# Causal and local attention on one core: next tile's key to VectorE, projections spread over tiles, rotation factors and masks moved

## The chip, the cores and the metric

One core of one Trainium2 chip. The metric is the device time of one execution in microseconds; before the change the median of three runs is 559.31 (558.82 to 559.9). All times below are microseconds unless marked ns. Engines: PE is TensorE, DVE VectorE, ACT ScalarE, POOL GpSimd, SP the engine that issues most DMAs.

## The reference

Input x is 2048 tokens of 128 numbers. First an attention block, then two layers of local attention with a gated feed-forward block, each of the two parts with a residual and a layer norm:

```
# part 1: one head of 128, rotary, each token sees itself, all before it, and ONE after it
scores = einsum(rot(x Wq), rot(x Wk)) / sqrt(128)
mask   = tril(ones(T, T), k=1)
x      = layernorm(x + softmax(where(mask, scores, -inf)) @ (x Wv))
# part 2, for each of 2 layers: 8 heads of 64, windows of 64 tokens, each window sees itself and the one before
h = shift_token(x)                      # second half of the features from the token before
q, k, v = split(h @ wqkv)
q, k = l2norm(q) * q_scale, l2norm(k) * k_scale
q, k = rotary_xpos(q, k)                # q*cos*s + half(q)*sin*s, k*cos/s + half(k)*sin/s
sim  = (8 q) k^T, masked where i < j or i > j + 64 or j == -1
x = x + softmax(sim) v @ wo
h = layernorm(shift_token(x)) * lg + lb
a, g = split(h @ w1 + b1);  x = x + (a * gelu(g)) @ w2 + b2
# at the end: x = layernorm(x_of_part_1 + x)
```

## The kernel before, in words

The 2048 tokens are 16 tiles of 128 (TILES) and four groups of 512 (GROUPS). Every engine has its own program, in one hand-written order, and waits on semaphores of the others; `after(engine, semaphore, n)` waits until the semaphore has reached n, where n is positive. PSUM has eight banks of 512 columns, and each stage divides them by hand.

**First stage.** x arrives by four DMAs as `x_tok`, which lives in the memory of the later rotation tables, `scaled`. PE transposes it (into `xt`), and `project1(j)` (L537, L543) makes queries, keys and values of a group in banks 4 to 7; VectorE applies the rotation (`rope1_chunk`), ScalarE and GpSimd split the result in a high and a low part (`qk_high`, `qk_low`). Groups 0 and 1 are projected ahead of the tiles, group 2 between tiles 3 and 4 and group 3 between tiles 7 and 8. Tile i of the queries: PE makes the scores against all keys up to one token beyond the tile (L559, mask added by L561 and L563 as products with an identity, banks 0 to 3), VectorE takes the row maximum (L1033) and the bias, ScalarE the exponential with its sum (L853), PE transposes the probabilities in lots of up to four blocks (L574), ScalarE or VectorE copies each lot out of PSUM (`save1`; L234 on VectorE), and PE multiplies with the values (L585). The single key beyond the tile is a lot of its own, `None`: PE transposes one column (L571), an engine copies the 1x128 result (L231), and PE adds a product of one row (L582) with `vx`, a copy of the first row of every value tile, which SP moves there by DMA on one partition. `residual1` on VectorE divides by the sum and adds x (L1042). At the end the tiles are normalised (L1064), transposed and saved as `x0` (L1069).

**Projections of a layer.** GpSimd splits the shifted input into high and low (`stage`, L397, L399), PE makes q, k, v of a tile (L648 to L650), ScalarE copies, squares and takes roots (L870 to L884), VectorE forms norms (L1128 to L1146), GpSimd scales q (L422, L424). Values go through `v_tmp` (L879) and a DMA of SP to `v_dram`. The rotation tables, four of 512 KB, are loaded by SP into `scaled` at the end of the first stage for layer 0, and at the end of layer 0's local attention for layer 1. GpSimd multiplies them by q_scale and k_scale, chunk by chunk of four tiles: `scale_cos` (L406) and two `scale_sin` (L414), the first chunk among the projections, the other three among the tiles of the local attention.

**Local attention.** One software pipeline over 16 tiles with two buffers. For tile t, per engine:

- PE: `scores(t)` (L694, 32 products of 64x64 into two banks), `keys_to_psum(t + 1)` (transposes L667 of the cosine part and L668 of the sine part, summed in PSUM), `values(t - 2)` (L717), `queries_to_psum(t + 1)`, `masks(t + 1)` (L683: two products of 512 columns that write the mask into the score banks, onto which the scores are then summed), `transpose_probs(t - 1)` first half (L705), `project_out(t - 2)` (L726, needs `ot`), second half of the transposes.
- DVE: `maximum(t)` (L1179, one reduction of four heads per bank), `times_sin(t + 2)` half 0 (L1162), `save_out(t - 2)` (L1191, `ot`), `residual(t - 2)` (L1197), `times_sin(t + 2)` half 1, `invert_sums(t)` (L1185).
- ACT: exponentials of four heads (L905, from PSUM into `sc`, with the sum as an accumulator output), key and query copies (L891, L896), `save_pt` (L911), the other four heads, `save_pt`.
- POOL: `front(t + 2)` (L431, the products with the cosines, 128x1024), then, when the sums are inverted, the probabilities of tile t (L457, 128x1024), then a scaling of a chunk if one is due.

The feed-forward block follows (hidden size 341 in chunks of 128, the groups of 512 tokens in turn). ScalarE's tables are loaded when a function needs another one.

Of the kernel before, what the change touches and what calls it, by code (L numbers as in the profile page):

```python
# [15 lines left out]
P = 128  # L16
# [22 lines left out]
def build(nc, x, w_qkv1, rope1, w_qkv, q_scale, k_scale, w_o, ln_g, ln_b, w_1, b_1, w_2, b_2, xpos, out):  # L39
# [7 lines left out]
    with ctx:  # L47
# [12 lines left out]
        mask2 = sb("mask2", [P, PAIRS, 2, WINDOW], BF)  # L60
        mask2_first = sb("mask2_first", [P, PAIRS, 2, WINDOW], BF)
# [17 lines left out]
        flat = scaled[:].rearrange("p a s t d -> p (a s t d)")  # L79
        x_tok = flat[:, 0:N].rearrange("p (t d) -> p t d", d=D)  # L80
        w1st = flat[:, N:N + 5 * P].rearrange("p (a e) -> p a e", a=5)
# [6 lines left out]
        vx = xb[0:1, 0:N].rearrange("p (t d) -> p t d", d=D)  # L88
# [7 lines left out]
        rinv = sb("rinv", [P, 2])  # L96

# [7 lines left out]
        ptx = big[:, 2 * N + 1024:2 * N + 1152]  # L105
# [41 lines left out]
        s_t1, s_pv1, s_ri1, s_o1 = sem("p1_transposed"), sem("out1"), sem("rinv1"), sem("res1")  # L147
        s_te1 = {"scalar": sem("pt1_saved_by_scalar"), "vector": sem("pt1_saved_by_vector")}
# [58 lines left out]
        for i in range(TILES):  # L207
            lots = [list(range(k, min(k + 4, i + 1))) for k in range(0, i + 1, 4)]
            lots += [None] * (keys1(i) > P * (i + 1))
# [15 lines left out]
        def save1(eng, copy, lot):  # L225
# [4 lines left out]
            if keys is None:  # L230
                ins = copy(ptx[0:1, :], ps[0:1, 4 + lot % 2, 0:P])  # L231
            else:
                m = P * len(keys)
                ins = copy(ptb[:, lot % 2, 0:m], ps[:, 4 + lot % 2, 0:m])  # L234
            ins.then_inc(s_te1[who], 1)
# [6 lines left out]
        def _(sp):  # L242
            for j in range(GROUPS):
                sp.dma_start(x_tok[:, 4 * j:4 * j + 4, :], x.rearrange("b (t p) d -> p (b t) d", p=P)[:, 4 * j:4 * j + 4, :]).then_inc(s_x[j], 16)
                if j == 0:
                    sp.dma_start(w1st[:], w_qkv1.rearrange("a p e -> p a e")).then_inc(s_w1st, 16)
            for j in range(GROUPS):
                part = slice(GROUP * j, GROUP * (j + 1))
# [19 lines left out]
            def load_tables():  # L268
                for c in range(2):
                    for s in range(2):  # L270
                        sp.dma_start(scaled[:, c, s], xpos[c, s].rearrange("(t p) d -> p t d", p=P)).then_inc(s_tab, 16)
            sp.wait_ge(s_x0p, GROUPS)
            load_tables()


            for l in range(DEPTH):
# [18 lines left out]
                if l + 1 < DEPTH:  # L295
                    sp.wait_ge(s_tc, TILES * (l + 1))
                    sp.wait_ge(s_ts, 2 * TILES * (l + 1))
                    load_tables()
# [11 lines left out]
        def _(pool):  # L310
# [20 lines left out]
            for m in (mask2, mask2_first):  # L331
                chain(g.memset(m[:], 0.0))
                for w, (a, b) in enumerate(HALVES):


                    for half in range(2):
                        own = half == w
                        v = m[a:b, :, half, :]
                        chain(g.affine_select(out=v, in_=v, compare_op=ALU.is_ge, fill=NEG, base=0,
                                              pattern=[[0, PAIRS], [-1 if own else 1, WINDOW]],  # L340
                                              channel_multiplier=1 if own else -1))
            chain(g.memset(mask2_first[0:64, :, 1, :], NEG))
# [3 lines left out]
            for buffer in (xa, xb):  # L346
                chain(g.memset(buffer[64:128, 0:1], 0.0))
            g.memset(x0[64:128, 0:1], 0.0).then_inc(s_const, 1)
# [29 lines left out]
            split_wqkv(0)  # L378
            split_w12(0)
            for j in range(2, GROUPS):  # L380
                qk_low(j)
            pool.wait_ge(s_qks, 64)
            for l in range(DEPTH):
# [18 lines left out]

                def scale_cos(c):
                    rows = slice(CHUNK * c, CHUNK * (c + 1))
                    v = scaled[:, 0, :, rows, :]
                    g.tensor_tensor(v, v, qkscale[:, l][:, :, None, :].to_broadcast([P, 2, CHUNK, DH]),  # L406
                                    ALU.mult).then_inc(s_scaled, 1)

                def scale_sin(c):
                    rows = slice(CHUNK * c, CHUNK * (c + 1))  # L410
                    for h in range(2):
                        o, i = slice(32 * h, 32 * h + 32), slice(32 * (1 - h), 32 * (1 - h) + 32)
                        v = scaled[:, 1, :, rows, o]
                        g.tensor_tensor(v, v, qkscale[:, l, :, i][:, :, None, :].to_broadcast([P, 2, CHUNK, 32]),  # L414
                                        ALU.mult).then_inc(s_scaled, 1)
# [20 lines left out]
                for t in range(TILES):  # L436
                    if t + 2 < TILES:
                        stage(t + 2, t % 2)
                    if t == TILES - 5:
                        pool.wait_ge(s_tab, 64 * (l + 1))  # L440
                        scale_cos(0)
                    if t == TILES - 4:
                        scale_sin(0)
# [7 lines left out]
                def step(t, u):  # L451
# [8 lines left out]
                    if c < TILES // CHUNK:  # L460
                        if t % CHUNK == 0:
                            scale_cos(c)
                        if t % CHUNK == 1:
                            scale_sin(c)
# [47 lines left out]
        def _(pe):  # L512
# [3 lines left out]
            for t in range(TILES):  # L516
                pe.wait_ge(s_x[t // 4], 16)
                ins = tr(ps[:, t // 4, P * (t % 4):P * (t % 4 + 1)], x_tok[:, t, :], ident[:])
                if t % 4 == 3:
                    ins.then_inc(s_xtp, 1)  # L520
            pe.wait_ge(s_w1st, 16)

# [802 lines left out]
```

## Time and profile before

| what | value |
|---|---|
| runs | 558.82, 559.31, 559.9; median 559.31 |
| the profiled execution, its own time | 560.95 |
| its span in the profile | 559.2 |
| mean granted clock of TensorE | 0.936 of full speed |
| busy: PE, ACT, DVE, POOL | 482.2, 352.7, 327.7, 322.7 |
| first tile's scores of the first stage, end of the stage | 18.80, 138.4 |
| local attention of layer 0, of layer 1 (windows) | 188 to 288, 389 to 489 |

The span is what the profiler saw between the first and the last instruction; the execution's own time has some start and end around it. Engine rows give the start, the duration, the line of the kernel, the operation with its output and inputs, the count where several equal ones stand in a row, and in brackets how long the engine had been idle and which engine's instruction ended that. A duration is from issue to the end of the instruction: an instruction that is held up by something else than a semaphore shows it as a longer duration, and the next one on the same engine can start before the end of the one before.

### The profile page before, as it was taken

How to read it: one execution, taken by the hardware profiler on the slowest of the kernel's cores; microseconds unless marked ns; L12 is line 12 of the kernel's file. 1: busy time of each engine (PE TensorE's matmuls, PEld its weight loads, DVE VectorE, ACT ScalarE, POOL GpSimd, SP SyncE). 2: the span in 40 equal slices, each digit the busy share in tenths (PEclk: the TensorE clock that was granted, in tenths of full speed). 3: DMA queues.
4: the chain of work that ended last, by engine and by line, in shares of the span. 5: the costliest groups of instructions: out<-in, count | busy, mean ns of one | idle time of the engine just before them, and what ended most of it. 6: DMA issues, size and time to landing. Idle time of an engine off the chain costs nothing.

```text
span 559.2 us, 12109 instructions
## 1 busy us (share of the span) xinstructions
PE 482.2 (86%) x4405; PEld 385.4 (69%) x4405; DVE 327.7 (59%) x651; ACT 352.7 (63%) x1011; POOL 322.7 (58%) x311
## 2 busy tenths in 40 slices
PE   6598999998798779999998597996799999994983
PEld 3367788886675668888885475775688888863752
DVE  1536645357599566666641654996665756534464
ACT  2315343333698577777786754993877777777564
POOL 6731010001389897878734475799878787552591
PEclk9859999998899799999999798998899999997896
DMA  8500000000923512222238000323022232310002
GB/s 292 135 0 2 2 1 1 0 2 2 206 113 114 141 40 79 76 79 78 81 108 154 0 1 1 132 114 122 3 77 78 78 92 82 91 41 1 0 2 75
DMA packets 42182, 37.69 MB, mean 67 GB/s; under 512 B 21986, under 2 KB 28428, under 8 KB 42124
## 3 DMA queue, kind: packets, MB, share of 16 engines
q1 hardware_dynamic: 42124, 36.92, 23.1%
q8 instruction: 36, 0.59, 0.4%
q14 instruction: 22, 0.18, 0.1%
HBM read 27.47 MB, written 9.44 MB: 66 GB/s over the span
## 4 chain that ended last, share of the span: by engine, by line
PE 49%; POOL 23%; issue 10%; ACT 6%; DVE 6%; SPq 4%; DMA 1%; POOLq 0%; ACTq 0%; DVEq 0%
POOL qk_all L424 5%; PE ps L559 5%; POOL big L431 4%; PE ps L726 4%; PE ps L705 4%; PE ps L717 4%; PE ps L585 3%; PE ps L667 3%; PE ps L694 3%; PE ps L783 3%; PE ps L784 3%; PE ps L785 3%; PE ps L574 3%; PE ps L668 2%; DVE nmax L1033 2%
## 5 line engine op out<-in xcount | busy, mean ns | idle before, releaser
L905 ACT ACTIVATE big<-ps,smax 128x128 f32<-128x128 f32 x256 | 90.6, 371 | 30.1 <-DVE smax L1179 30.1
L457 POOL TENSOR_TENSOR big<-big,sinv 128x1024 f32<-128x1024 f32 x32 | 60.7, 1898 | 54.6 <-DVE sinv L1185 54.6
L431 POOL TENSOR_TENSOR big<-qk_all,scaled 128x1024 f32<-128x1024 f32 x32 | 86.2, 2693 | 0.5
L667 PE MATMUL ps<-ident,big 128*128 128x128 f32 x256 | 65.7, 295 | 8.2 <-POOL big L431 8.0
L905 ACT ACTIVATION_READ_ACCUMULATOR big<-ps,smax 128x1 f32 x256 | 53.7, 210 | 0.0
L1179 DVE TENSOR_REDUCE smax<-ps 128x4 f32<-128x512 f32 x64 | 41.2, 686 | 15.3 <-PE ps L694 14.5
L667 PEld LDWEIGHTS ps<-ident,big 128*128 128x128 f32 x256 | 37.6, 147 | 16.5 <-issue 10.3
L911 ACT ACTIVATE big<-ps 128x512 f32<-128x512 f32 x64 | 38.8, 606 | 13.5 <-PE ps L705 13.2
L648 PE MATMUL ps<-wqkv_hi,hs_hi 128*128 128x512 f32 x96 | 40.6, 423 | 6.9 <-ACT v_tmp L879 2.9
L397 POOL CAST hs_hi<-x 128x128 fp32r<-128x128 f32 x16 | 4.7, 296 | 70.5 <-DVE x L1069 61.8
L585 PE MATMUL ps<-qk_all,big 128*128 128x128 f32 x272 | 39.6, 288 | 3.5 <-DVE big L234 2.1
L853 ACT ACTIVATE big<-ps,bias 128x129 f32<-128x129 f32 (+15 forms) x16 | 18.7, 1169 | 37.9 <-DVE bias L1036 37.8
L705 PE MATMUL ps<-ident,big 128*128 128x128 f32 x256 | 39.4, 276 | 3.6 <-ACT big L911 1.9
L694 PE MATMUL ps<-kring,qt 64*64 64x128 f32 x1024 | 37.0, 284 | 3.9 <-ACT qt L896 3.9
L482 POOL TENSOR_TENSOR gu_lo<-big,gu_hi 128x512 fp32r<-128x512 f32 (+1 forms) x24 | 30.4, 1291 | 16.6 <-ACT gu_hi L960 16.4
L649 PE MATMUL ps<-wqkv_lo,hs_hi 128*128 128x512 f32 x96 | 39.3, 410 | 0.0
L650 PE MATMUL ps<-wqkv_hi,hs_lo 128*128 128x512 f32 x96 | 39.3, 409 | 0.0
L705 PEld LDWEIGHTS ps<-ident,big 128*128 128x128 f32 x256 | 29.4, 141 | 13.9 <-POOL big L457 4.0
L585 PEld LDWEIGHTS ps<-qk_all,big 128*128 128x128 f32 x272 | 34.6, 197 | 6.2 <-DVE big L234 3.9
L726 PE MATMUL ps<-ot,wo 128*128 128x128 f32 x256 | 34.2, 277 | 4.4 <-DVE ot L1191 4.4
L1162 DVE TENSOR_TENSOR big<-qk_all,scaled 128x512 f32<-128x512 f32 x32 | 29.5, 933 | 13.2 <-POOL scaled L414 12.9
L726 PEld LDWEIGHTS ps<-ot,wo 128*128 128x128 f32 x256 | 31.4, 192 | 7.5 <-issue 7.5
(168 smaller groups left out, 1329.8 us busy)
## 6 DMA issues: line engine op xcount, KB each, us to landing
v_dram<-v_tmp SPq DMA_DIRECT2D x32, 256.0 KB, 2.0
vs<-v_dram SPq DMA_DIRECT2D x32, 256.0 KB, 2.8
vm<-v_dram SPq DMA_DIRECT2D x62, 128.0 KB, 3.1
scaled<-in_xpos SPq DMA_DIRECT2D x8, 512.0 KB, 7.1
qk_all<-in_rope SPq DMA_DIRECT2D x4, 512.0 KB, 7.6
wqkv<-in_w_qkv SPq DMA_DIRECT2D x2, 768.0 KB, 7.2
scaled<-in_x SPq DMA_DIRECT2D x4, 256.0 KB, 4.7
out<-qk_all SPq DMA_DIRECT2D x4, 256.0 KB, 2.3
```

Source lines behind the costliest of these rows:

```text
L431: g.tensor_tensor(tc[u].rearrange("p (s h) d -> p s h d", s=2), qk_all[:, t].rearrange("p (s h) d -> p s h d", s=2), scaled[:, 0, :, t:t + ...
L457: g.tensor_tensor(pr.rearrange("p (b k) -> p b k", b=8), sc[u].rearrange("p (b k) -> p b k", b=8), sinv[:, :, None].to_broadcast([P, 8, P] ...
L585: ins = mm(ps[:, 6 + i % 2, 0:P], ptb[:, lot % 2, P * a:P * (a + 1)], v1[:, k, :], start=k == 0, stop=lot == ends1[i] - 1 and a == len(key ...
L648: mm(ps[:, 3 * u + a, :], hs_hi[:, u, :], wqkv_hi[:, part], start=True, stop=False)
L649: mm(ps[:, 3 * u + a, :], hs_hi[:, u, :], wqkv_lo[:, part], start=False, stop=False)
L650: mm(ps[:, 3 * u + a, :], hs_lo[:, u, :], wqkv_hi[:, part], start=False, stop=True).then_inc(s_proj, 1)
L667: mm(ps[:, bank, P * g:P * (g + 1)], cos[:, c:c + P], ident[:], is_transpose=True, start=True, stop=False)
L694: ins = mm(ps[w0:w1, score_bank(u, b), P * g:P * (g + 1)], qt[h0:h1, g, w], keys[h0:h1, g], start=False, stop=True, skip_group_check=True)
L705: ins = tr(ps[:, 4, P * a:P * (a + 1)], pr[:, c:c + P], ident[:])
L726: ins = mm(ps[:, 0, 0:P], wo[:, l, g, :], ot[:, g, :], start=g == 0, stop=g == PAIRS - 1)
L905: act_fn(sc[u][:, P * c:P * (c + 1)], ps[:, score_bank(u, b), P * g:P * (g + 1)], ACT.Exp, bias=smax[:, u, c:c + 1], accum_out=ssum[:, c:c ...
L1179: v.tensor_reduce(smax[:, u, PAIRS * b:PAIRS * (b + 1)], ps[:, score_bank(u, b), :].rearrange("p (c k) -> p c k", c=4), AX.X, ALU.max, neg ...
```

## The change

1. First stage, next key: the lots `None`, with L571, the copy of one row and L582, go. `residual1(i)` on VectorE gets two instructions on partitions 96 to 127 instead: the probability of the next key times the inverse of the sum, and its product with `vx`, added to `x_tok`. `vx` now lies in xb[96:128], of which GpSimd clears the 32 rows in the set-up, and the DMAs write row 127.
2. First stage, projections: ahead of the tiles the transposes of x are interleaved with the projections of groups 0 and 1; groups 2 and 3 are made in parts (q, k, v) at tiles 1 to 6, in banks 2 and 3; the rotation is done by halves. GpSimd makes qk_low(2) ahead of split_w12(0).
3. Rotation factors: `x_tok` moves to `big`, so that `scaled` is free early. SP loads the cosine tables after the second move of `vx` and the sine tables after the fourth; GpSimd scales all four chunks for layer 0 in the first stage. Layer 1 is as before.
4. Local attention: the masks are no longer added on PE. They become fp32, 128x128 for a head. VectorE's maximum becomes eight tensor_tensor_reduce a tile, one per head, each of which adds scores (PSUM) and mask (SBUF), writes the negated sum to `sc`, and its minimum to `smax`. The exponential reads `sc` with scale -1, and waits for its own head.
5. ScalarE's tables are loaded by hand ahead of need in five places: Sqrt after the last exponential of the first stage, Exp after the last root of the projections, Ln at the last tile of the local attention, Gelu ahead of the feed-forward groups, Sqrt after the last gelu.
6. Two mask products of a tile of the first stage become one where they lie in one bank.

The core of the diff:

```diff
+            def load_table(c):
+                for s in range(2):
+                    sp.dma_start(scaled[:, c, s], xpos[c, s].rearrange("(t p) d -> p t d", p=P)).then_inc(s_tab, 16)
+            sp.wait_ge(s_const, 1)
             for j in range(GROUPS):
                 sp.wait_ge(s_v, j + 1)
-                sp.dma_start(vx[0:1, 4 * j:4 * j + 4, :], v1[0:1, 4 * j:4 * j + 4, :]).then_inc(s_vx[j], 16)
+                rows = slice(max(4 * j, 1), 4 * j + 4)
+                sp.dma_start(vx[31:32, rows, :], v1[0:1, rows, :]).then_inc(s_vx[j], 16)
+                if j == 1:
+                    load_table(0)
+            load_table(1)
...
             split_wqkv(0)
+            qk_low(2)
             split_w12(0)
-            for j in range(2, GROUPS):
-                qk_low(j)
+            qk_low(3)
...
             pool.wait_ge(s_qks, 64)
+            pool.wait_ge(s_tab, 64)
+            for c in range(TILES // CHUNK):
+                scale_cos(0, c)
+                scale_sin(0, c)
...
-                    act.wait_ge(s_mx, 2 * T + b + 1)
                     for g in range(PAIRS):
                         c = PAIRS * b + g
-                        act_fn(sc[u][:, P * c:P * (c + 1)], ps[:, score_bank(u, b), P * g:P * (g + 1)], ACT.Exp,
+                        act.wait_ge(s_mx, 8 * T + c + 1)
+                        act_fn(sc[u][:, P * c:P * (c + 1)], sc[u][:, P * c:P * (c + 1)], ACT.Exp, scale=-1.0,
                                bias=smax[:, u, c:c + 1], accum_out=ssum[:, c:c + 1]).then_inc(s_exp, 1)
...
+                if i + 1 < TILES:
+
+                    last = slice(96, 128)
+                    v.tensor_scalar(prow[last, i % 2:i % 2 + 1], pbuf[last, i % 2, P * (i + 1):P * (i + 1) + 1],
+                                    rinv[last, i % 2:i % 2 + 1], None, ALU.mult).then_inc(s_xp, 1)
+                    dve.wait_ge(s_xp, i + 1)
+                    dve.wait_ge(s_vx[(i + 1) // 4], 16)
+                    v.scalar_tensor_tensor(x_tok[last, i, :], vx[:, i + 1, :], prow[last, i % 2:i % 2 + 1], x_tok[last, i, :],
+                                           ALU.mult, ALU.add).then_inc(s_xk, 1)
+                    dve.wait_ge(s_xk, i + 1)
...
             for i in range(TILES + 1):
-                if i and i % 4 == 0 and i // 4 + 1 < GROUPS:
-                    rope1_chunk(i // 4 + 1)
...
+                if 1 <= i <= 6 and (i - 1) % 3 < 2:
+                    rope1_half(2 + (i - 1) // 3, (i - 1) % 3)
...
                 def maximum(t, T, u):
-                    after(dve, s_exp, 8 * (T - 1))
+                    after(dve, s_pn, T - 1)
                     for b in range(2):
                         dve.wait_ge(s_s, 2 * T + b + 1)
-                        v.tensor_reduce(smax[:, u, PAIRS * b:PAIRS * (b + 1)], ps[:, score_bank(u, b), :].rearrange("p (c k) -> p c k", c=4),
-                                        AX.X, ALU.max, negate=True).then_inc(s_mx, 1)
+                        for g in range(PAIRS):
+                            c, s = PAIRS * b + g, ps[:, score_bank(u, b), P * g:P * (g + 1)]
+                            v.tensor_tensor_reduce(sc[u][:, P * c:P * (c + 1)], s, (mask2_first if t == 0 else mask2)[:].rearrange("p a k -> p (a k)"), scale=-1.0,
+                                                   scalar=-NEG, op0=ALU.add, op1=ALU.min, accum_out=smax[:, u, c:c + 1]).then_inc(s_mx, 1)
```

On PE, `masks` and its call go, and the scores start their sums themselves (start=True) after `s_mx` of the tile before last.

## Rows read from the trace of the kernel before

**Rows 1.** The page, part 1: busy us (share of the span) and instructions of each engine.

```profile
PE 482.2 (86%) x4405; PEld 385.4 (69%) x4405; DVE 327.7 (59%) x651; ACT 352.7 (63%) x1011; POOL 322.7 (58%) x311
```

**Rows 2.** Windows of the first stage; columns as in the first line.

```profile
core 0: us, PE busy (x) PEld busy (x) DVE busy (x) ACT busy (x) POOL busy (x), PEclk, DMA share, GB/s
...
28.00:42.00 14.00, 13.29 (x40) 8.56 (x40) 4.92 (x16) 2.37 (x8) 4.44 (x9) 0.56 0.00 0
42.00:70.00 28.00, 25.25 (x165) 20.20 (x164) 16.84 (x39) 11.46 (x23) 2.54 (x2) 1.00 0.01 2
70.00:131.00 61.00, 57.98 (x415) 50.57 (x413) 29.25 (x67) 24.13 (x36) 2.53 (x2) 1.00 0.00 1
```

**Rows 3.** Timeline of PE: start, us, engine, line, operation; one projection, then local attention.

```profile
36.65 5.43 PE L537 MATMUL ps<-qk_all,scaled 128*128 128x512 f32 x8 [0.71 <-DVE scaled L1042]
...
233.58 1.13 PE L726 MATMUL ps<-ot,wo 128*128 128x128 f32 x8 [0.82 <-DVE ot L1191]
...
239.17 0.59 PE L683 MATMUL ps<-mask,ident_bf 128*128 128x512 bf16 x2
239.60 0.60 PE L705 MATMUL ps<-ident,big 128*128 128x128 f32 x4
240.04 1.06 PE L726 MATMUL ps<-ot,wo 128*128 128x128 f32 x8
```

**Rows 4.** Timeline of VectorE in the local attention of layer 0.

```profile
191.86 2.88 DVE L1162 TENSOR_TENSOR big<-qk_all,scaled 128x512 f32<-128x512 f32 x2
...
232.75 0.68 DVE L1191 COPY ot<-ps 128x512 f32<-128x512 f32 x1
...
242.80 1.29 DVE L1179 TENSOR_REDUCE smax<-ps 128x4 f32<-128x512 f32 x2 [0.22 <-PE ps L694]
244.01 1.09 DVE L1162 TENSOR_TENSOR big<-qk_all,scaled 128x512 f32<-128x512 f32 x1
245.03 0.68 DVE L1191 COPY ot<-ps 128x512 f32<-128x512 f32 x1
```

**Rows 5.** Timeline of GpSimd in the local attention of layer 0.

```profile
191.24 2.35 POOL L431 TENSOR_TENSOR big<-qk_all,scaled 128x1024 f32<-128x1024 f32 x1
195.58 1.90 POOL L457 TENSOR_TENSOR big<-big,sinv 128x1024 f32<-128x1024 f32 x1 [1.99 <-DVE sinv L1185]
...
236.27 1.90 POOL L457 TENSOR_TENSOR big<-big,sinv 128x1024 f32<-128x1024 f32 x1 [1.22 <-DVE sinv L1185]
...
242.66 1.90 POOL L457 TENSOR_TENSOR big<-big,sinv 128x1024 f32<-128x1024 f32 x1 [1.71 <-DVE sinv L1185]
244.51 2.81 POOL L431 TENSOR_TENSOR big<-qk_all,scaled 128x1024 f32<-128x1024 f32 x1
...
289.07 1.90 POOL L457 TENSOR_TENSOR big<-big,sinv 128x1024 f32<-128x1024 f32 x1 [4.55 <-DVE sinv L1185]
```

**Rows 6.** VectorE's statistics (L1112): four in a row, and the group's mean.

```profile
538.65 0.87 DVE L1112 BATCH_NORM_STATS2 stats<-qk_all 128x6 f32<-128x128 f32 x4
...
L1112 DVE BATCH_NORM_STATS2 stats<-qk_all 128x6 f32<-128x128 f32 x12 | 2.6, 280 | 0.7 <-ACT qk_all L963 0.7
```

**Rows 7.** Groups by line: busy us, mean ns, idle before.

```profile
L582 PE MATMUL ps<-xb,big 1*128 1x128 f32 x30 | 8.1, 355 | 3.6 <-DMA xb<-qk_all 3.3
```

**Rows 8.** Timeline of ScalarE in the projections of layer 0 and layer 1.

```profile
151.03 0.60 ACT L879 ACTIVATE v_tmp<-ps 128x512 f32<-128x512 f32 x1 [3.68 <-DMA v_dram<-v_tmp]
...
347.03 1.28 ACT L884 ACT_TABLE_LOAD   x1
```

**Rows 9.** Timeline of GpSimd in the projections of layer 0.

```profile
171.59 1.29 POOL L406 TENSOR_TENSOR scaled<-scaled,qkscale 128x512 f32<-128x512 f32 x1
...
174.95 1.43 POOL L414 TENSOR_TENSOR scaled<-scaled,qkscale 128x256 f32<-128x256 f32 x2
```

**Rows 10.** Timeline of ScalarE in the local attention: an exp and its second record.

```profile
237.35 0.19 ACT L905 ACTIVATION_READ_ACCUMULATOR big<-ps,smax 128x1 f32 x1
237.44 0.36 ACT L905 ACTIVATE big<-ps,smax 128x128 f32<-128x128 f32 x1
```

More of the change, by code:

```diff
@@ L347, in _ @@
                 chain(g.memset(buffer[64:128, 0:1], 0.0))
+            chain(g.memset(xb[96:128, 0:N], 0.0))
             g.memset(x0[64:128, 0:1], 0.0).then_inc(s_const, 1)
@@ L579, in product1 @@
                 await_saved1(pe, lot)
[L580 to L586 removed]
+                for a, k in enumerate(keys):
+                    ins = mm(ps[:, 6 + i % 2, 0:P], ptb[:, lot % 2, P * a:P * (a + 1)], v1[:, k, :],
+                             start=k == 0, stop=k == i)
                 ins.then_inc(s_pv1, 1)
@@ L609, in finish_output1 @@
                     product1(lot)
-            for j in range(2):
-                project1(j)
+            transpose_x(0)
+            pe.wait_ge(s_w1st, 16)
+            project_qk1(0, 0)
+            project_qk1(0, 1)
+            transpose_x(1)
+            project_v1(0)
+            project_qk1(1, 0)
+            project_qk1(1, 1)
+            project_v1(1)
+            transpose_x(2)
+            transpose_x(3)
             for i in range(TILES + 1):
-                projecting = i and i % 4 == 0 and i // 4 + 1 < GROUPS
-                if projecting:
-                    project1(i // 4 + 1)
-                elif i:
+                if i:
                     start_output1(i - 1)
@@ L675, in queries_to_psum, with scores @@
                     transposes(t, T, u, 0, 1)
-                def masks(t, T, u):
+                def scores(t, T, u):
+                    even = kring[:, :, 0:4:3, :] if u == 0 else kring[:, :, 1:3, :]
+                    odd = kring[:, :, u:u + 3:2, :]
                     if t == 0:
@@ L680, in masks @@
                         pe.wait_ge(s_ks, TILES * (l + 1))
-                    after(pe, s_exp, 8 * (T - 1))
-                    for b in range(2):
-                        mm(ps[:, score_bank(u, b), :], ident_bf[:], (mask2_first if t == 0 else mask2)[:].rearrange("p g a k -> p (g a k)"),
-                           start=True, stop=False, skip_group_check=True)
-                def scores(t, T, u):
-                    even = kring[:, :, 0:4:3, :] if u == 0 else kring[:, :, 1:3, :]
-                    odd = kring[:, :, u:u + 3:2, :]
+                    after(pe, s_mx, 8 * (T - 1))
                     pe.wait_ge(s_kev, T + 1)
@@ L826, in _, with save_xt @@
             act_fn = nc.scalar.activation
-            for j in range(GROUPS):
+            def save_xt(j):
                 act.wait_ge(s_xtp, j + 1)
@@ L1070, in _ @@
             for j in range(2):
-                rope1_chunk(j)
+                for s in range(2):
+                    rope1_half(j, s)
             for i in range(TILES + 1):
-                if i and i % 4 == 0 and i // 4 + 1 < GROUPS:
-                    rope1_chunk(i // 4 + 1)
                 if i < TILES:
```

223 lines of the change are left out of this document (112 added, 111 removed).

## The prediction

> **What bounds the kernel now.** I read the page first: PE is busy 86% of the span and no other engine over 63% [rows 1], so PE is the first suspect, but a share is an average over stages, and the change touches three of them. The windows by stage come next: in the first stage PE is busy nearly throughout, but from 28 to 42 us at a granted clock of 0.56 and from 42 to 70 at 1.00 [rows 2]. Then the timelines of the local attention, where the kernel spends two times 100 us, engine by engine, for one ordinary tile.
>
> PE: the masks (L683) go in at 239.17, the next transposes (L705) at 239.60, and project_out (L726) at 240.04 without a wait [rows 3]. A tile takes 6.39, from one start of the probabilities to the next (236.27 to 242.66 [rows 5]), and PE does not stop in it. Where PE does stop, it is for `ot`: 0.82 at 233.58, behind a late save_out (L1191) [rows 3].
>
> VectorE, same tile: both maxima from 242.80, times_sin half 0 (L1162) issued at 244.01, save_out at 245.03 [rows 4]. GpSimd: probabilities (L457) from 242.66, and front (L431) at 244.51 right behind them, with no wait; the next time as well [rows 5]. Now read the durations against each other. The reader is to see that L1162 and GpSimd's instructions do not run together. At 191.86 two halves took 2.88 on VectorE; front had begun at 191.24 and ran 2.35, to 193.59 [rows 4, 5]. So the halves stood for 1.73 and then needed some 0.58 each. The other way round, L1162 of 244.01 got in behind the probabilities, and the front issued at 244.51 took 2.81, 0.46 more than the undisturbed one [rows 4, 5]. Whoever comes second waits for the whole instruction of the first. That decides this forecast.
>
> **First stage, next tile's key and projections.** Removed on PE: 30 records of L582, two in each of 15 tiles, 8.1 us [rows 7]; VectorE gets two small instructions on 32 partitions instead, beside PE. The stage's tiles are a chain of scores, maximum, exp and transposes, and PE's products count on it only where PE is late; I give half, 4.0. Projections: group 2 holds PE from 36.65 on (L537, 5.43 at the low clock), after a wait of 0.71 [rows 3]. At full clock its eight records would be 5.43 x 0.56 = 3.0. Spread over tiles 1 to 6, both groups return about 2 x 4 us of work to a PE that has 2.75 free in 28.0 [rows 2], so most of it stays on the path; what is saved is the low clock and the waits, 2.4 + 0.7, and for group 3, already at full clock, the wait once more, 0.7. Sum 7.8. Against it: PE waited 3.3 for the vx DMA [rows 7]; now residual1(0) waits for it on VectorE, and a rope half and the maximum of tile 2 are queued behind it, for which PE then waits. I charge 2.3 of the 3.3. Net -5.5; ends: -10 if all of it shows and the clock rises early, -2 if the low clock stays to the end of the projections. The x_tok move costs nothing, an address. The two masking matmuls of a tile become one where they meet in a bank: under 0.1 a tile, inside that range.
>
> **Rotation factors.** Today the table loads stand on SP's queue ahead of the v_dram writes, and ScalarE waits 3.68 for one of those (L879 at 151.03) [rows 8]. The loads move into the first stage, which moves almost nothing by DMA after 42 us [rows 2], so this goes: -3.7 (ends -5 with the clock that falls behind it, -2). The first chunk's scaling stood between the projections of layer 0 on GpSimd, 1.29 + 1.43 [rows 9], with GpSimd's chain behind it: -2.7 (0 if another engine takes its place). In the first stage GpSimd is nearly idle (2.53 of 61.0 us) [rows 2], which hides all four chunks, 4 x 2.72. On SP two of the loads now stand between the moves of vx; the rows behind them are needed at tile 7, so that costs nothing. qk_low(2) goes ahead of split_w12 on GpSimd, which nobody awaits before the first feed-forward. Layer 1 keeps its scaling.
>
> **Table loads of ScalarE.** The load at 347.03, 1.28, has DVE and PE behind it [rows 8]; preloaded after the last gelu: -1.3. The other loads lie beside other work today: 0, within 1 either way.
>
> So far: -5.5 - 3.7 - 2.7 - 1.3 = **-13.2**.
>
> **Masks of the local attention.** PE loses two matmuls a tile, 0.43 (239.17 to 239.60 [rows 3]), 6.39 becomes 5.96. VectorE exchanges two maxima of 512 columns (1.21 to the next issue, [rows 4]) for eight tensor_tensor_reduce of 128. The trace has none. Lower end for one: four statistics of 128 columns take 0.87, each 0.28 long, so 0.197 apart [rows 6]. But each also writes a [128,1] minimum from its accumulator. ScalarE's exps do that in this kernel with a second record (0.19 long), and the next exp starts 0.09 behind its start [rows 10]. I take 0.197 + 0.09 = 0.29; upper end 0.28 + 0.19 = 0.47, if nothing overlaps. Eight are 2.3 (1.6 to 3.8).
>
> The choice hardly matters above 0.22, and here is why. In today's tile, front is issued 1.71 behind the start of the maxima (244.51 - 242.80), and L1162 1.21 behind it [rows 4, 5]. L1162 wins by half a microsecond. With 2.3 it arrives 0.6 late: front has the port, runs 2.35, and L1162 starts at 1.71 + 2.35 = 4.06. Anything between 1.71 and 4.06 (0.22 to 0.5 each) gives the same. Save_out then starts 0.51 later (a half's 0.58 less 0.07, by which it starts ahead of the half's end: 245.03 against 244.01 + 1.09), at 4.57 instead of 2.23. From save_out to the next start of the probabilities, with PE waiting for it, the trace has 3.52 (232.75 to 236.27 [rows 4, 5]). From the probabilities, which lie 0.14 ahead of the maxima: 0.14 + 4.57 + 3.52 = 8.23 a tile, against 6.39 today; it reproduces itself, as all of PE's later work and the next inverse move along.
>
> Layer 0: today 14 periods from 195.58 to 289.07, 93.5 [rows 5]. Thirteen have a front behind the probabilities, the last none: 13 x 8.23 + 6.0 = 113.0, **+19.5** (the scaling that goes out of it is counted therein). Layer 1: six of the thirteen have a scaling between probabilities and front, behind which L1162 can still slip in; I leave them as they are. Seven x 1.84 - 0.4 = **+12.5**.
>
> One rule is to be weighed here. The row of the statistics alone, 8 x 0.197 = 1.58, would let L1162 in ahead of front by 0.13 and give the first rival's time. The Trainium skill (VectorE: DVE Perf Modes, "Two Vector instructions with no wait between them") counts an operation that also writes out its accumulator as two instructions, the main one and an accumulator read; by it the eight would be sixteen, L1162 would come late, and the time would be that of the forecast. No run here shows it on VectorE yet; ScalarE's pairs of records agree [rows 10].
>
> **Sum.** -13.2 + 19.5 + 12.5 = +18.8 on the profiled execution's 560.95: 579.75. That execution lies 1.64 above the median of 559.31; taken off, **578**.
>
> **Rivals.** (a) The accumulator costs nothing, 0.21 or less apiece. Place: the gap of 1.71 ahead of front; below it L1162 waits for the probabilities as today, and PE alone sets the tile. Layer 0: 14 x 5.96 = 83.4, -10.1; layer 1: eight ordinary tiles at -0.43, -3.4. With -13.2: 534.2, less 1.64: **533**, faster. For it: the row of the statistics. Against it: ScalarE's second records. (b) Slow reductions, but no lock-out, because VectorE gets the port at a pause of front. Then VectorE's chain is 0.14 + 2.3 + 0.51 + 3.52 = 6.47 a tile. Layer 0: 13 x 6.47 + 6.0 = 90.1, -3.4; layer 1: 7 x 0.08 - 0.4 = +0.2. With -13.2: 544.55, less 1.64: **543**, faster. Against it: 191.86, where two halves waited for all of front. (c) The change doesn't do what it says outside the local attention: the early projections find PE full, vx stalls VectorE, the clock stays low, and nothing of 5.5 is gained; on top of the forecast 583.5, on top of (b) 548.5.
>
> **Numbers.** Forecast 0.58, within it (c) 0.1; (a) 0.2; (b) 0.16; 0.06 for mixtures, in which only some tiles are locked out and which lie between 548 and 568. The forecast's own range is 568 to 586: 0.3 a tile on twenty tiles, and the ends of the other terms. For 8 in 10 the range must take in both sides: 531 to 585 leaves out somewhat under half of (a) and the top of the forecast. A measurement of this kernel can tell 0.2%, 1.1 us, from no change. Faster 0.36, within 0.04, slower 0.60: (b) and the mixtures hold what lies near zero.
>
> **What would show it.** Right: L1162 of half 0 with some 2.4 us or more in the ordinary tiles of layer 0, front at 2.35 instead of 2.81, `ot` waits of PE of about 2 us, tiles 8.2 us apart. A group of accumulator records on VectorE, or reductions 0.27 or more apart. ScalarE without the 3.68 wait, no load of 1.28 at the start of layer 1's projections, the first stage done some 5 us earlier. Wrong: reductions 0.21 apart and L1162 still ahead of front, tiles 6.0 apart (a); L1162 short although issued behind front (b); or a first stage as long as before (c).

## The result and the profile after

The changed kernel takes 534.54 us (median of four runs, 533.75 to 541.95) against 559.07 for the kernel before (median of four): ratio 0.956, 95% interval 0.953 to 0.958. It is faster by 4.4%; the forecast was 578, 3.4% slower. The profiled execution took 534.12, its span is 532.0 at a granted clock of 0.958. One run of the changed kernel (541.95) and two of e2 below (546.0, which is the profiled one, and 547.3) are over 1.5% longer than the fastest run of their kernel: the ratios and intervals leave them out, the medians do not. Where the 27 us of span went, read from the starts of the same work in both traces:

| stretch | before | after | difference |
|---|---|---|---|
| to the last exponential of the first stage | 123.27 | 115.35 | -7.9 |
| from there to the first probabilities of layer 0 | 72.3 | 65.9 | -6.4 |
| fourteen periods of layer 0's local attention | 93.5 | 86.35 | -7.1 |
| from the last probabilities of layer 0 to the first of layer 1 | 102.9 | 101.0 | -1.9 |
| fourteen periods of layer 1's local attention | 93.5 | 90.9 | -2.6 |

A period is the time from one start of the probabilities on GpSimd to the next. Another 1.4 went behind the last probabilities of layer 1 (63.7 and 62.3). This is one profile on either side. In all the profiles with the same code there the last exponential of the first stage stands at 114.98 to 116.91, the way from there to the first probabilities takes 65.9 to 68.3, and the stretch between the layers 100.1 to 103.9. So the first two rows are good to some 2 us, the fourth can't be told from nothing, and only the periods repeat to some 0.4, if tiles like the late one below are set aside.

Part 1 of the page after; to be read against [rows 1]: PE has lost 33 us of work, VectorE has 25 more.

```profile
PE 448.8 (84%) x4284; PEld 363.4 (68%) x4284; DVE 352.6 (66%) x1118; ACT 356.3 (67%) x1007; POOL 320.1 (60%) x312
```

VectorE's groups at the new maximum, by form (busy us, mean ns): each reduction of 128 columns has a second record, the accumulator's.

```profile
L1206 DVE CUSTOM_DVE_ANT_0 big<-ps,mask 128x128 f32<-128x128 f32 x240 | 53.1, 286 | 4.6 <-PE ps L693 3.8
...
L1206 DVE DVE_READ_ACCUMULATOR2_ANT smax<- 128x1 f32 x256 | 21.2, 83 | 0.0
```

VectorE's timeline after, one ordinary tile of layer 0 and the start and end of the one tile in it that was late. It answers to [rows 4].

```profile
217.05 0.29 DVE L1206 CUSTOM_DVE_ANT_0 big<-ps,mask 128x128 f32<-128x128 f32 x1 [0.18 <-PE ps L693]
217.26 0.08 DVE L1206 DVE_READ_ACCUMULATOR2_ANT smax<- 128x1 f32 x1
217.26 0.29 DVE L1206 CUSTOM_DVE_ANT_0 big<-ps,mask 128x128 f32<-128x128 f32 x1
217.47 0.08 DVE L1206 DVE_READ_ACCUMULATOR2_ANT smax<- 128x1 f32 x1
...
218.74 0.69 DVE L1187 TENSOR_TENSOR ts<-qk_all,scaled 128x512 f32<-128x512 f32 x1
219.34 0.68 DVE L1218 COPY ot<-ps 128x512 f32<-128x512 f32 x1
...
223.33 0.29 DVE L1206 CUSTOM_DVE_ANT_0 big<-ps,mask 128x128 f32<-128x128 f32 x1
223.64 0.08 DVE L1206 DVE_READ_ACCUMULATOR2_ANT smax<- 128x1 f32 x1
223.71 0.29 DVE L1206 CUSTOM_DVE_ANT_0 big<-ps,mask 128x128 f32<-128x128 f32 x1
...
224.98 2.79 DVE L1187 TENSOR_TENSOR big<-qk_all,scaled 128x512 f32<-128x512 f32 x1
227.70 0.68 DVE L1218 COPY ot<-ps 128x512 f32<-128x512 f32 x1
```

GpSimd's timeline over the same tiles, which answers to [rows 5]:

```profile
216.94 1.90 POOL L459 TENSOR_TENSOR big<-big,sinv 128x1024 f32<-128x1024 f32 x1 [1.36 <-DVE sinv L1212]
218.80 2.85 POOL L433 TENSOR_TENSOR big<-qk_all,scaled 128x1024 f32<-128x1024 f32 x1
223.01 1.90 POOL L459 TENSOR_TENSOR big<-big,sinv 128x1024 f32<-128x1024 f32 x1 [1.36 <-DVE sinv L1212]
224.87 2.36 POOL L433 TENSOR_TENSOR big<-qk_all,scaled 128x1024 f32<-128x1024 f32 x1
231.21 1.90 POOL L459 TENSOR_TENSOR big<-big,sinv 128x1024 f32<-128x1024 f32 x1 [3.99 <-DVE sinv L1212]
233.06 2.83 POOL L433 TENSOR_TENSOR big<-qk_all,scaled 128x1024 f32<-128x1024 f32 x1
237.25 1.90 POOL L459 TENSOR_TENSOR big<-big,sinv 128x1024 f32<-128x1024 f32 x1 [1.36 <-DVE sinv L1212]
```

PE at the same two places, `project_out`, which answers to [rows 3]:

```profile
220.31 1.06 PE L725 MATMUL ps<-ot,wo 128*128 128x128 f32 x8
...
228.52 1.13 PE L725 MATMUL ps<-ot,wo 128*128 128x128 f32 x8 [1.99 <-DVE ot L1218]
```

Read the three together. The reductions start 0.21 apart, and the accumulator's record (0.08 long) starts at the same time as the next reduction: it takes no place of its own in the row. Eight of them end so early that times_sin half 0 is issued at 218.74, 0.06 ahead of front at 218.80. Half 0 then takes 0.69, front 2.85, PE goes on at 220.31 without a wait, and the next probabilities are 6.07 behind the last. In the next tile the third reduction starts 0.38 behind the second instead of 0.21; half 0 is issued at 224.98, 0.11 behind front (224.87). Now front takes 2.36 and half 0 2.79, PE waits 1.99 for `ot`, and the tile takes 8.20 (223.01 to 231.21). That is the forecast's tile, once, among twelve of 6.04 to 6.07. Below, a tile in which half 0 comes behind front in this way is called a lost tile.

The first stage after: VectorE at residual1(0), which waits 5.27 for the vx DMA, then PE, idle for 6.02 at the next projection. Its row names no releaser; by the program it waits for the rope half that is queued behind residual1(0) on VectorE.

```profile
27.22 0.35 DVE L1062 SCALAR_TENSOR_TENSOR big<-xb,prow,big 32x128 f32<-32x128 f32 x1 [5.27 <-DMA xb<-qk_all]
```

```profile
29.82 3.48 PE L536 MATMUL ps<-qk_all,scaled 128*128 128x512 f32 x4 [6.02 <-issue]
```

ScalarE after, in the projections of layer 0 and of layer 1, which answers to [rows 8]: no wait ahead of `v_tmp` (L888), no table load ahead of the root (L893).

```profile
138.05 0.60 ACT L888 ACTIVATE v_tmp<-ps 128x512 f32<-128x512 f32 x1
...
325.28 0.59 ACT L883 ACTIVATE big<-ps 128x512 f32<-128x512 f32 x1
325.75 0.22 ACT L893 ACTIVATE rn<-ss 128x16 f32<-128x16 f32 x1
```

### The profile page after: what moved, and what is told of

Same layout as the page of the kernel before. It is cut to its first block, busy times and chain, and to the rows that moved or that the text cites. A ratio compares the mean times of both kernels' runs of the same rounds, so it can differ in the third digit from the quotient of the medians.

```text
span 532.0 us, 12319 instructions
## 1 busy us (share of the span) xinstructions
PE 448.8 (84%) x4284; PEld 363.4 (68%) x4284; DVE 352.6 (66%) x1118; ACT 356.3 (67%) x1007; POOL 320.1 (60%) x312
## 4 chain that ended last, share of the span: by engine, by line
PE 46%; DVE 16%; POOL 15%; issue 7%; ACT 6%; POOLq 0%; DVEq 0%; ACTq 0%
PE ps L725 5%; PE ps L716 5%; PE ps L704 4%; PE ps L671 4%; PE ps L693 4%; PE ps L564 4%; PE ps L672 3%; POOL qk_all L426 3%; PE ps L781 3%; DVE nmax L1047 3%; PE ps L782 3%; PE ps L783 3%; PE ps L584 2%; POOL big L433 2%; POOL gu_lo L484 2%
## 5 line engine op out<-in xcount | busy, mean ns | idle before, releaser
L915 ACT ACTIVATE big<-big,smax 128x128 f32<-128x128 f32 x256 | 99.2, 390 | 19.2 <-DVE smax L1206 19.2
L433 POOL TENSOR_TENSOR big<-qk_all,scaled 128x1024 f32<-128x1024 f32 x32 | 88.4, 2761 | 0.2
L1206 DVE CUSTOM_DVE_ANT_0 big<-ps,mask 128x128 f32<-128x128 f32 x240 | 53.1, 286 | 4.6 <-PE ps L693 3.8
L671 PEld LDWEIGHTS ps<-ident,big 128*128 128x128 f32 x256 | 37.3, 146 | 18.9 <-issue 10.2
L915 ACT ACTIVATION_READ_ACCUMULATOR big<-big,smax 128x1 f32 x256 | 48.2, 188 | 0.0
L584 PE MATMUL ps<-qk_all,big 128*128 128x128 f32 x272 | 37.2, 281 | 5.2 <-DVE big L230 2.7
L654 PE MATMUL ps<-wqkv_hi,hs_lo 128*128 128x512 f32 x96 | 37.9, 395 | 0.0
L653 PE MATMUL ps<-wqkv_lo,hs_hi 128*128 128x512 f32 x96 | 37.9, 395 | 0.0
L1047 DVE TENSOR_REDUCE nmax<-ps 128x1 f32<-128x129 f32 (+15 forms) x16 | 20.6, 1289 | 25.1 <-PE ps L567 20.5
L1187 DVE TENSOR_TENSOR big<-qk_all,scaled 128x512 f32<-128x512 f32 x32 | 31.8, 1004 | 6.0 <-POOL scaled L392 5.6
```

What stands on the lines that cost most here:

```text
L433: g.tensor_tensor(tc[u].rearrange("p (s h) d -> p s h d", s=2), qk_all[:, t].rearrange("p (s h) d -> p s h d", s=2), scaled[:, 0, :, t:t + ...
L584: ins = mm(ps[:, 6 + i % 2, 0:P], ptb[:, lot % 2, P * a:P * (a + 1)], v1[:, k, :], start=k == 0, stop=k == i)
L653: mm(ps[:, 3 * u + a, :], hs_hi[:, u, :], wqkv_lo[:, part], start=False, stop=False)
L671: mm(ps[:, bank, P * g:P * (g + 1)], cos[:, c:c + P], ident[:], is_transpose=True, start=True, stop=False)
L915: act_fn(sc[u][:, P * c:P * (c + 1)], sc[u][:, P * c:P * (c + 1)], ACT.Exp, scale=-1.0, bias=smax[:, u, c:c + 1], accum_out=ssum[:, c:c + ...
L1206: v.tensor_tensor_reduce(sc[u][:, P * c:P * (c + 1)], s, (mask2_first if t == 0 else mask2)[:].rearrange("p a k -> p (a k)"), scale=-1.0, ...
```

## The experiments

Medians of one kernel scatter by up to 1% (534.5, 539.9 and 536.2 for the changed kernel in three sets of runs), five times the 0.2% that the prediction counted on, and the clock granted between stages differs from run to run (165 to 182 us: 0.90 in the changed kernel's profile, 0.72 in that of e3). So three kinds of numbers are given: the ratio to the kernel before in the same set of runs, the median, and periods from a profile.

**Half 0 a little later (e1, e2).** The changed kernel with small memsets on VectorE behind the maximum; e2 has four.

```diff
                     if t + 2 < TILES:
+                        for _ in range(4):
+                            v.memset(spare[:, 4 * T + _:4 * T + _ + 1], 0.0)
                         times_sin(t + 2, T + 2, u, 0)
```

> The changed kernel with one small memset (128x1) on VectorE between the maxima and times_sin half 0. Theory A (lock-out at the port decides, and the changed kernel wins the race by 0.06 us a tile: half 0 issued 1.69 behind the start of the maxima, front 1.75): half 0 comes some 0.07 later, loses in all or most ordinary tiles, runs 2.8 there, and these tiles take 8.2 instead of 6.07. Thirteen tiles in layer 0, one of them lost already, and seven in layer 1: up to +40, 555 to 575 us. Rival R (the one long half at 224.98 had another cause, no race): the 0.07 hides in the slack, 534.5.

> The same with four memsets, some 0.25 to 0.3 us. Theory A: lost in every ordinary tile of layer 0 and seven of layer 1, front ends when it ends, so the size of the delay does not matter: 572 to 577 us, and no more than e1 where e1 lost everywhere. Rival S (VectorE's chain just gets longer by the delay): at most 32 x 0.3 = +10, 544 us.

Measured: e1 540.8 (0.964, 0.959 to 0.969), e2 543.54 (0.962, 0.954 to 0.970). Both expectations of many lost tiles missed. e2 lies where its rival S put it (544), but not for that reason: its ordinary tiles still take 6.04 to 6.07. VectorE's timeline of an ordinary tile of e2, and front in it:

```profile
202.35 0.29 DVE L1207 CUSTOM_DVE_ANT_0 big<-ps,mask 128x128 f32<-128x128 f32 x1
...
202.59 0.06 DVE L1233 MEMSET spare<- 128x1 f32 x1
202.59 0.69 DVE L1188 TENSOR_TENSOR big<-qk_all,scaled 128x512 f32<-128x512 f32 x1
202.60 0.08 DVE L1233 MEMSET spare<- 128x1 f32 x3
```

```profile
202.62 2.88 POOL L434 TENSOR_TENSOR big<-qk_all,scaled 128x1024 f32<-128x1024 f32 x1
```

The four memsets and half 0 all start within 0.03 (the last of the three in the lower row at 202.62): the four ahead take 0.03 of the lead and no more. Half 0 still leads front by 0.03. In the profiles two tiles of 8.20 stand in e1 (one in each layer), and four of 8.2 to 9.0 in layer 0 of e2. So these two said little about the price of a lost tile, only that the lead is a matter of hundredths.

**Half 0 late for certain (e6), and front made to wait (e6w).** A ninth reduction ahead of the eight; in e6w front waits for half 0 of its tile too.

```diff
+                        if b == 0:
+                            v.tensor_tensor_reduce(spare[:, 0:P], ps[:, score_bank(u, 0), 0:P], mask2[:].rearrange("p a k -> p (a k)"), scale=-1.0,
+                                                   scalar=-NEG, op0=ALU.add, op1=ALU.min, accum_out=spare[:, P:P + 1])
                         for g in range(PAIRS):
...
+                        pool.wait_ge(s_ts, 2 * (T + 2) + 1)
                         front(t + 2, T + 2, u)
```

> The changed kernel with a ninth reduction ahead of the eight (first head, into a spare tile that nobody reads), so that times_sin half 0 is issued 1.90 behind the start of the maxima instead of 1.69, and front, 1.75 behind, is always ahead. e1 and e2 delayed it by under 0.05, since memsets run beside the instructions in front. Theory A: all thirteen tiles of layer 0 and seven of layer 1 at 8.2: 534.5 - 2.1 + 20 x 2.13 = 575, 570 to 578 us. Rival S (no lock-out for good, VectorE's chain grows by 0.21): 535 to 539 us.

> The same ninth reduction, and front waits for half 0 of its tile as in e3. Theory A: the ninth reduction costs nothing but its 0.21, no tile of 8.2 is left: 534 to 539 us, 30 us or more under e6. Rival S: the same as e6 within 3 us.

Measured: e6 583.24, ratio 1.044 (1.040 to 1.049); e6w 537.93, ratio 0.964 (0.959 to 0.969). VectorE, GpSimd and PE in a tile of e6:

```profile
230.65 0.29 DVE L1206 CUSTOM_DVE_ANT_0 spare<-ps,mask 128x128 f32<-128x128 f32 x1
...
230.86 0.28 DVE L1210 CUSTOM_DVE_ANT_0 big<-ps,mask 128x128 f32<-128x128 f32 x1
...
232.55 2.81 DVE L1188 TENSOR_TENSOR ts<-qk_all,scaled 128x512 f32<-128x512 f32 x1
235.29 0.68 DVE L1222 COPY ot<-ps 128x512 f32<-128x512 f32 x1
```

```profile
230.60 1.90 POOL L460 TENSOR_TENSOR big<-big,sinv 128x1024 f32<-128x1024 f32 x1 [3.99 <-DVE sinv L1216]
232.45 2.36 POOL L434 TENSOR_TENSOR big<-qk_all,scaled 128x1024 f32<-128x1024 f32 x1
238.80 1.90 POOL L460 TENSOR_TENSOR big<-big,sinv 128x1024 f32<-128x1024 f32 x1 [3.99 <-DVE sinv L1216]
```

```profile
236.11 1.13 PE L726 MATMUL ps<-ot,wo 128*128 128x128 f32 x8 [2.01 <-DVE ot L1222]
```

Half 0 comes 0.10 behind front and takes 2.81, PE waits 2.01, the tile takes 8.20. So it is in twelve periods of layer 0 (8.20 to 9.00), and in the seven of layer 1 that have no scaling (8.20 to 9.02). The wait on GpSimd takes 45 us off e6 with the ninth reduction still there: it is the order of these two instructions, not VectorE's work.

e6 came out 5 above its range. Its lost tiles are not more than were counted; five of them are longer than 8.3. TensorE's granted clock in the middle of the run, e6 and then the changed kernel:

```profile
core 0: us, PE busy (x) PEld busy (x) DVE busy (x) ACT busy (x) POOL busy (x), PEclk, DMA share, GB/s
165.00:285.00 120.00, 92.32 (x1265) 79.43 (x1263) 94.57 (x337) 76.81 (x281) 68.58 (x37) 0.90 0.24 72
```

```profile
165.00:285.00 120.00, 106.62 (x1555) 90.70 (x1555) 85.58 (x359) 94.50 (x340) 84.42 (x41) 0.99 0.38 100
```

Read tile by tile, the five lost tiles of 8.54 to 9.02, together 3.2 us above 8.20, have a granted clock of 0.81 to 0.86 (a mean of the full 2.4 GHz and of stretches at 1.2), those of 8.20 to 8.28 one of 0.89 to 1.00. In all of e6 PE stands 37.4 us ahead of project_out, waiting for `ot`, in e6w 6.1; there the clock is 1.00 in layer 0 and 0.98 in layer 1. That the waits bring the clock down is likely by this pair, but was not tested by itself; the expectation had not counted it.

**Front waits, in the changed kernel (e3, e11).**

> The changed kernel, front of the tiles 2 to 15 waits for times_sin half 0 of its own tile, so half 0 can't lose. Theory A: no tile of 8.2 is left, 2.1 us less than the profiled run of the changed kernel with its one lost tile, and less spread between runs: 530.5 to 533 us. Rival: front starts later by the semaphore, PE waits for its cosines, 535 to 540 us.

> Front waits for half 0 (the kernel of e3), beside the changed kernel on the same chip. Theory A: no tile of 8.2; 0 to 2 us below the changed kernel, by what that loses. Rival: the wait costs in the projections' last tiles, the same or up to 3 us more.

Measured: e3 537.05 (0.957, 0.952 to 0.962), above its range of 530.5 to 533; e11 535.52 (0.956, 0.951 to 0.961). Beside e11 ran the changed kernel itself, e10:

> The changed kernel itself once more, on the chip of the others. Theory A: ordinary tiles 6.07, and here and there, where a reduction comes 0.15 late, one of 8.2; not in the same tile as in the first profile. 533 to 537 us, 2.1 apart by the number of lost tiles.

It took 539.86 (0.963, 0.957 to 0.970), above its range too, and 4.3 above e11, where 0 to 2 was expected. In both profiles with the wait no period of layer 0 is above 6.34, and fourteen take 84.4 where the changed kernel has 86.35: the 2.0 of its lost tile. The medians' intervals overlap, so the gain of the wait is shown by the periods and not by the medians. The lost tile of e10 is the same tile as in the first profile, not another one as expected.

**The masks, taken out and alone (e4, e5).** e4 is the changed kernel with L683, the two reductions and exponentials from PSUM of before; e5 is the kernel before with the eight reductions.

```diff
-                        for g in range(PAIRS):
-                            c, s = PAIRS * b + g, ps[:, score_bank(u, b), P * g:P * (g + 1)]
-                            v.tensor_tensor_reduce(sc[u][:, P * c:P * (c + 1)], s, ...
+                        v.tensor_reduce(smax[:, u, PAIRS * b:PAIRS * (b + 1)], ps[:, score_bank(u, b), :].rearrange("p (c k) -> p c k", c=4),
+                                        AX.X, ALU.max, negate=True).then_inc(s_mx, 1)
```

> The changed kernel with the masks as before: products on PE, two reductions of 512 columns on VectorE, exponentials from PSUM. All else of the change stays. If the masks are worth what the ordinary tiles show (6.45 to 6.07 us, fourteen in layer 0, less one lost tile, and 2.6 us in layer 1): 534.5 + 4 + 2.6 = 541 us. If the masks carry the whole gain of the local attention (-7.1 and -2.6): 544 us. If they are worth nothing: 534.5 us.

> The kernel before with the masks part alone: eight tensor_tensor_reduce a tile on VectorE, no masks on PE, exponentials from SBUF. Reductions 0.211 apart. Both layers then have the scaling of the factors in their tiles, as layer 1 of the changed kernel, which lost 2.6 us in fourteen periods: 559.1 - 5.2 = 554 us, plus 2.1 for each tile in which half 0 loses the port. The prediction on record for this part alone was +32: 591 us.

Measured: e4 542.05 (0.967, 0.962 to 0.972), e5 556.7 (0.993, 0.989 to 0.997). In e4 the ordinary tiles are back at 6.39 to 6.51, and fourteen take 89.7 and 93.5. In e5 they are at 6.03 to 6.07, and fourteen take 90.4 and 90.8, 3.0 and 2.7 less than before. The masks moved are a gain of 0.43 in an ordinary tile, as the rival had it, and nothing in the tiles with a scaling. e5 was expected at 554, with 5.2 for the two layers; its periods give 5.7, its median 2.8.

**Tables loaded late (e7).** The changed kernel with the loads and the scaling of layer 0 in their old places.

> The changed kernel with the rotation tables loaded after the first stage and scaled among the projections and tiles of layer 0, as before; all else of the change stays. Priced by the stages: the way from the last exponential of the first stage to the first probabilities gets back most of the 6.4 us that it lost, and layer 0's tiles go from 84.3 (without a lost tile) to layer 1's 90.9: 534.5 - 2 + 6.4 + 6.5 = 545 us, 542 to 548. The prediction had 6.4 for the first and nothing by itself for the second: 541 us.

Measured: 549.66 (0.985, 0.981 to 0.988). ScalarE in the projections of layer 0 waits again:

```profile
143.21 0.60 ACT L884 ACTIVATE v_tmp<-ps 128x512 f32<-128x512 f32 x1 [4.72 <-DMA v_dram<-v_tmp]
```

From the last exponential to the first probabilities 72.2 instead of 65.9; fourteen periods of layer 0 92.5 instead of 86.35, each with one lost tile. Both halves of the expectation are there, 6.3 and 6.2. The median lies above the range of 542 to 548: the lost tile, which the expectation had taken off, stayed.

**No loads by hand (e8).**

> The changed kernel without its five loads by hand; each table is then loaded where a function first needs it. The prediction gave 1.3 to the one ahead of layer 1's projections and nothing to the others: 534.5 + 1.3 = 535.8 us. If Sqrt after the first stage and Exp ahead of the exponentials counted too, 1.28 each: 538.4 us.

Measured: 539.9 (0.965, 0.960 to 0.970), beside 539.86 for the changed kernel in the same set of runs: no difference that can be told. The load is back at its old place, on the chain of the profile, but what the 1.28 is worth in the whole stays open.

```profile
328.14 1.28 ACT L891 ACT_TABLE_LOAD   x1
```

**Next key on PE (e9).** The lots `None`, L571, the copies and L582 again, and no instructions for it on VectorE.

> The changed kernel with the next tile's key as before: transposed, copied and multiplied as a lot of its own on PE, no instructions for it on VectorE. The prediction gave half of PE's 8.1 us to the path: 534.5 + 4.0 = 538.5 us. If PE's records all lie on the path 542.5; if none does, 534.5 us.

Measured: 541.85 (0.966, 0.959 to 0.974), against 539.86 beside it. Medians can't tell this; the profiles can: the last exponential of the first stage starts at 121.52, in the changed kernel's profiles at 115.35, 116.02 and 115.57, and in all eleven profiles with this first stage at 114.98 to 116.91. The key is worth 4.6 to 6.5. The part that repeats best is from the exponential of tile 5 to the last: 71.5 in e9 and 68.1 to 68.2 in the eleven.

**vx moved early (e12, e13).** SP issues the first move of vx ahead of the weight loads; e13 has front waiting too.

```diff
+            sp.wait_ge(s_const, 1)
+            sp.wait_ge(s_v, 1)
+            sp.dma_start(vx[31:32, 1:4, :], v1[0:1, 1:4, :]).then_inc(s_vx[0], 16)
             for l in range(DEPTH):
                 sp.dma_start(wo[:, l], w_o[l]...
```

> The changed kernel with the first move of vx issued by SP ahead of its long list of small weight loads instead of behind it. In the changed kernel VectorE waits 5.27 us for it at tile 0 and PE 6.02; the prediction charged 2.3. If the charge is the size of it: 2 to 3 us less than the changed kernel beside it. If the wait is all on the path: 5 us less, 529 to 531 in an undisturbed run. If weights or wqkv come late in its place: no change.

> Both: vx early, and front waits for half 0. If the two add: 2 us below e12 by the lost tile, 527 to 530 us, the least of all kernels.

> The changed kernel beside them on the same chip: 534 to 541 us, ordinary tiles 6.07, one or two of 8.2.

Measured side by side: e12 533.74 (0.954, 0.950 to 0.957), e13 532.54 (0.952, 0.948 to 0.955), the changed kernel e14 536.24 (0.961, 0.957 to 0.966). VectorE at the product with vx and PE behind it, in e14 and then in e12:

```profile
27.00 0.35 DVE L1062 SCALAR_TENSOR_TENSOR big<-xb,prow,big 32x128 f32<-32x128 f32 x1 [4.78 <-DMA xb<-qk_all]
```

```profile
29.59 3.75 PE L536 MATMUL ps<-qk_all,scaled 128*128 128x512 f32 x4 [5.54 <-issue]
```

```profile
23.43 1.21 DVE L1064 SCALAR_TENSOR_TENSOR big<-xb,prow,big 32x128 f32<-32x128 f32 x1
```

```profile
28.18 1.96 PE L538 MATMUL ps<-qk_all,scaled 128*128 128x512 f32 x4 [1.50 <-issue]
```

The wait of 4.78 is gone, PE's idle time there falls from 5.54 to 1.50. From the first exponential to that of tile 5 it is 25.1 in e12 and in e13 and 27.4 in e14: 2.3 less. In the eleven profiles with the old place of the move this stretch takes 26.3 to 29.1, so that a gain is shown and its size is between 1 and 4. e12's median is 2.5 below e14's, though their intervals just overlap. e13 is the fastest kernel of all by its median, 3.7 below the changed kernel beside it, but above its expected 527 to 530. Its profile has both gains, the 25.1 and fourteen periods of 84.4; its interval overlaps that of e12, so the medians do not show that they add.

## Why the prediction was wrong

**The step that failed** is the price of one reduction: "I take 0.197 + 0.09 = 0.29". It is 0.211. The lower end was the statistics' 0.197 [rows 6], and the nearer row. I added what ScalarE's second record costs [rows 10], and took the two engines for alike. The second record is there, 256 times in the trace after, but the next reduction starts with it: to be two instructions is not to cost two places. The Trainium skill (VectorE: DVE Perf Modes, "Two Vector instructions with no wait between them") counts such an operation as two instructions; the trace agrees, with its 256 second records. The late times_sin that the prediction drew from it did not come. 8 x 0.211 = 1.69 lies below the 1.71 that the prediction gave for front, by 0.02; the trace has 0.06. On the other side of that edge the sum was 578, on this side 533, and it is 534.54: the first rival, to which the prediction gave a chance of 0.2, with its point of decision. That its 533 comes so close is in part luck: its local attention was to gain 13.5 and gained 9.7, and the rest, which was to gain 13.2, gained 17.5 in the profile.

**The lock-out was right**, and so was its price: a lost tile was forecast at 8.23 and takes 8.20 in the changed kernel and 8.20 to 9.00 in twelve periods of e6. With half 0 always late e6 takes 583.24; the forecast for that case was 578. The fourteen periods of e6 take 111.2 and 109.3 in the two layers; the forecast had 113.0 and 106.0.

**A step that was too sure**: "The choice hardly matters above 0.22". e6 bears that out, but the value taken was so far above the edge only by the term borrowed from another engine. With the ends 1.6 and 3.8 for eight and the edge at 1.71, the row nearest in kind, a VectorE instruction of 128 columns, stood at the winning end.

**Size of the masks' gain.** In rival (a) the tile was to become 5.96; it is 6.07. The 0.43 was right, but 6.39 was the shortest of the ordinary tiles; the others take 6.45 to 6.51, as e4 shows without the scalings. Layer 0 was to give 10.1, it gave 7.1, and 9.1 without its lost tile; layer 1 3.4, it gave 2.6.

**First stage**: forecast -5.5 within -2 to -10, measured -7.9, or 6.4 to 8.3 by the eleven profiles. The next key was mis-sized: 4.0, and 4.6 to 6.5 by e9. The charge for vx was 2.3, and 2.3 came back in e12; that the two agree to a tenth is luck, as the stretch scatters by more. The clock moved the way the prediction had it: from 28 to 42 us the granted clock is 0.83 instead of 0.56, so rival (c), in which the clock stays low and nothing is gained, is out. The projections by themselves, with that charge, were to give 1.5 (3.8 - 2.3); e9's trace against the one of before gives 1.75 (123.27 - 121.52), with its own wait for vx on PE.

**Rotation factors**: -6.4 for the way to the local attention, -6.4 measured, and 6.3 lost again in e7. Against all the profiles with the early tables it is 4.0 to 6.4, so the profile shown is at the good end. The table loads of ScalarE, -1.3: gone from the trace, not told apart in the times.

**Why one reduction comes 0.17 late** is settled in part. In every profile whose VectorE program is that of the changed kernel (that one, e3, e7, e8 and e10 to e14) it is the same reduction, the third of tile 7 in layer 0, although these kernels reach it between 222.2 and 234.7 us. Here it is in e12; in the changed kernel it is the one at 223.71 above.

```profile
222.33 0.29 DVE L1208 CUSTOM_DVE_ANT_0 big<-ps,mask 128x128 f32<-128x128 f32 x1
...
222.70 0.29 DVE L1208 CUSTOM_DVE_ANT_0 big<-ps,mask 128x128 f32<-128x128 f32 x1
```

The same profiles have a second one in tile 4 of layer 1, which has a scaling and is not lost, but takes 7.1 where tile 8 takes 6.7. In e1, with a memset in every tile, the late ones are others (tile 11 of layer 0, tile 12 of layer 1); in e6 and e6w, which share a program on VectorE, it is one and the same (tile 11 of layer 1); e5 and e9, with other programs, have none. So the delay hangs on the place in VectorE's program and not on the time; what happens at that place stays open.

## What to carry to other kernels

Where instructions of two engines keep each other out, as half 0 and front do here, look at the lead of the one over the other, in hundredths of a microsecond, before and after a change. A lead of 0.06 is lost to one instruction that comes 0.17 late, and a semaphore that fixes the order costs less than losing it (e6w against e6). A price that is not in the trace is taken from the nearest row of the same engine, and when the forecast flips between the two ends of a price, the chances should say so, whatever value one takes for the sum. A DMA of a few KB that others wait for does not belong behind a list of weight loads on the same queue (1 to 4 us here, by e12).

## What the runs showed of the hardware

An accumulator output on VectorE has a record of 83 ns, but the next reduction starts with it, 0.211 after the one before, 0.014 more than the statistics without such a record; on ScalarE the exp behind such a record starts 0.09 later than it. Four memsets of 128x1 and the instruction behind them started within 0.03. Half 0 on VectorE and front on GpSimd, both products of two inputs in SBUF, do not run together: with a lead of 0.03 to 0.06 half 0 goes first, 0.08 to 0.11 behind it waits for the whole of front. VectorE's 0.69 became 2.79 behind front, front's 2.36 became 2.85 behind VectorE. Where PE waits 2.0 in every tile, its granted clock fell to 0.90 over 120 us (e6), against 0.99 in the changed kernel.
